# VectorE's all-tile operations move into the next loop's program, GpSimd clears, and blocks join without GpSimd's drain

**Profiler page.** One profiled execution on the slowest core, in us unless ns is written; L12 is line 12 of the kernel. 1 busy time (PEld: TensorE's weight loads), 2 busy tenths in 40 slices (PEclk: granted clock), 3 DMA queues, 4 the chain that ended last, 5 costly groups with the idle time before them and its releaser, 6 DMA issues. The chain is left out here.

```text
span 4907.3 us, 71446 instructions
## 1 busy us (share of the span) xinstructions
PE 2007.1 (41%) x10811; PEld 1637.8 (33%) x10811; DVE 3364.5 (69%) x12428; ACT 1351.9 (28%) x3531; POOL 2804.3 (57%) x2891
## 2 busy tenths in 40 slices
PE   1000000000024445244444434443488798787884
PEld 1000000000024444223333223333367476576674
DVE  6651888898878888766666666666566565666664
ACT  0210111111113333211111001111156465465563
POOL 1465656566237777147777067776067376474673
PEclk9999999999965555565555655555699899898996
DMA  1011333333124444133333133333066365464562
GB/s 39 21 9 30 47 45 45 44 45 45 19 49 94 94 94 94 41 86 104 105 104 105 35 91 105 105 104 88 33 185 179 94 188 150 121 188 109 164 182 46
DMA packets 458116, 432.56 MB, mean 88 GB/s; under 512 B 285203, under 2 KB 362796, under 8 KB 457427
## 3 DMA queue, kind: packets, MB, share of 16 engines
q0 software_dynamic: 117728, 289.15, 24.6%
q1 hardware_dynamic: 340214, 141.76, 11.9%
HBM read 377.66 MB, written 52.93 MB: 88 GB/s over the span
## 5 line engine op out<-in xcount | busy, mean ns | idle before, releaser
L1660 POOL DMA_INDIRECT rows<-table,sources x1344 | 1299.9, 967 | 843.6 <-issue 396.7
L1708 PE MATMUL ps<-pv,ident 128*128 128x136 f32 (+1 forms) x2688 | 716.0, 446 | 1038.4 <-DVE pv L1809 1037.5
L1708 PEld LDWEIGHTS ps<-pv,ident 128*128 128x128 f32 x2688 | 611.3, 326 | 1138.9 <-DVE pv L1809 1138.9
L2536 POOL DMA_INDIRECT rows<-table,sources x768 | 738.3, 961 | 429.0 <-issue 252.7
L1078 POOL DMA_INDIRECT stage<-table,slot x520 | 503.9, 969 | 325.7 <-DMA slot<-slots 158.6
L899 PE MATMUL ps<-ident,htile 128*128 128x128 f32 x150 | 29.2, 340 | 1322.3 <-ACT htile L874 1316.2
L899 PEld LDWEIGHTS ps<-ident,htile 128*128 128x128 f32 x150 | 22.2, 177 | 1329.7 <-ACT htile L874 1317.7
L1673 ACT ACTIVATE pv<-dif 128x16 f32<-128x16 f32 x336 | 77.9, 232 | 1393.8 <-DVE dif L1797 1393.4
L1775 DVE TENSOR_TENSOR prod<-rows,stage 128x512 f32<-128x512 f32 x224 | 155.1, 692 | 364.1 <-issue 250.0
L2554 PE MATMUL ps<-stage,query_now 128*128 128x400 f32 x768 | 306.6, 526 | 98.0 <-ACT query_now L2648 98.0
L2437 DVE TENSOR_TENSOR prod<-rows,stage 128x512 f32<-128x512 f32 x192 | 133.0, 693 | 176.9 <-issue 148.9
(11 more groups left out here) (505 smaller groups left out, 5695.1 us busy)
## 6 DMA issues: line engine op xcount, KB each, us to landing
x_all<-edge_bias SPq DMA_DIRECT2D x192, 400.0 KB
rows<-table,sources POOLq DMA_INDIRECT x2112, 2.8
edge_bias<-stage SPq DMA_DIRECT2D x28, 800.0 KB
table<-stage SPq DMA_DIRECT2D x150, 128.0 KB
sources<-source_ranks SPq DMA_DIRECT2D x528, 2.0 KB
stage<-table,slot POOLq DMA_INDIRECT x520
slot<-slots SPq DMA_DIRECT2D x336, 4.0 KB, 1.7
slot<-slots SPq DMA_DIRECT2D x192, 2.0 KB
```

The source lines that it names most:

```text
L1660: G.indirect_dma_start(out=rows[:, j, r, 0:table.shape[1]], out_offset=None, in_=table, in_offset=bass.IndirectOffsetOnAxis(ap=sources[:, ...
L1708: mm = nc.tensor.matmul(ps[:, j % 2, 0:W], ident[:, :], pv[:, j, r, 0:W], start=(r == 0), stop=(r == RANKS - 1))
L2536: G.indirect_dma_start(out=rows[:, j, r, 0:table.shape[1]], out_offset=None, in_=table, in_offset=bass.IndirectOffsetOnAxis(ap=sources[:, ...
```

**Old kernel.**

| what | value |
|---|---|
| median of 3 runs | 4894.7 us (4887.84 to 4898.49) |
| profiled execution, its time and span | 4909.14 us, 4907.3 us |
| busy: VectorE, GpSimd, TensorE, ScalarE | 69%, 57%, 41%, 28% |
| VectorE, clearing of `acc` (128x3400), 3 times | 2.89 us each |
| GpSimd, clearing of `acc` in `attend` (128x3400), 3 times | 2.93 us each |
| GpSimd, addition on `h_all` in `attend` (128x512 and others), 21 times | 1.15 us each |
| VectorE's idle time at the joins that were looked at | 0.32 to 0.55 us |
| a load of 4 KB by SyncE's queue, from issue to landing | 1.7 us |
| first weighted loop: last row of its projection, first step, last sum | 2119.59 us, 2150.90 us, 2722.79 us |
| a dense layer's first block of bias scores is read | 3574.37 us |

**Computes.**

```python
# L2: transformer convolution, per layer, h of [n, 128], 4 heads of C = 32
q, k, v = (h @ Wq + bq), (h @ Wk + bk), (h @ Wv + bv)          # each [n, HEADS, C]
e = (edge_attr @ We).reshape(-1, HEADS, C)
alpha = einsum('ehc,ehc->eh', q[tgt], k[src] + e) / sqrt(C)
a = segment_softmax(alpha, tgt)
out = segment_sum((v[src] + e) * a[..., None], tgt)
x_r = h @ Wskip + bskip
beta = sigmoid(concat([out, x_r, out - x_r]) @ Wbeta)
h = relu(batchnorm(beta * x_r + (1 - beta) * out)) + h

# L3: per layer
Q, K, V = h @ WQ + bQ, h @ WK + bK, h @ WV + bV
attn = segment_softmax(sum(Q[dst] * K[src], -1) / sqrt(128), dst)
h = layernorm(h + segment_sum(attn[:, None] * V[src], dst) @ WO + bO)
```

**Change tried.** The three kinds of edit: nearly every block gets `no_gpsimd_drain=True`, so that GpSimd executes no drain where the block ends. Clearing the sums becomes GpSimd's work, at the start of the projection's block. The six operations over all tiles leave `project` and become `opening`, the first that VectorE does in `attention`'s block. In `project_dense` the addition of the bias on `h_all` also becomes GpSimd's, group by group behind the transposes.

```diff
-        with nc.Block() as block:
+        with nc.Block(no_gpsimd_drain=True) as block:
...
-        def project(src, weight, bias, dst_of, cols, table=None, width=0, afterwards=(), plus=None,
-                    dst=None):
+        def project(src, weight, bias, dst_of, cols, table=None, width=0, plus=None, dst=None, clear=False):
...
-                    for n, step in enumerate(afterwards):
-                        if n == 0:
-
-                            dve.wait_ge(evacuated, base + GROUP + T)
-                        vec_op(step())
-
...
+                if clear:
+                    @block.gpsimd
+                    def _(pool):
+                        clear_sums(pool)
+
+                if table is not None and table is not out:
...
-        def attention(table, width, heads, kind, loads, att_dst=None):
+        def attention(table, width, heads, kind, loads, att_dst=None, opening=()):
...
                 @block.vector
                 def _(dve):
+                    for do in opening:
+                        vec_op(do())
                     n, before = turns_of(dve)
...
-        clear_sums = (lambda: V.memset(acc[:, :], 0.0),
-                      lambda: V.memset(run_max[:, :, :], UNSET))
+        def clear_sums(pool):
+            pool_did.did(G.memset(acc[:, :], 0.0))
+            pool_did.did(G.memset(run_max[:, :, :], UNSET))
+            pool_did.need(pool, pool_did.n)
...
-                    afterwards=clear_sums + (
+                    clear=True)
+            attention(tables[2 + l], W2, HEADS, "weighted",
+                      into_L2(l + 1) if l + 1 < L2_LAYERS else into_L3(0) + [
+                          (v_out[:, 0:D], a["L3_gnn_bO"][0].partition_broadcast(P))],
+                      opening=(
 
                         lambda: V.tensor_tensor(ta[:, :, :], cols2[:, :, 2 * D:3 * D], spread(We, 1, T), ALU.mult),
                         lambda: V.tensor_reduce(qe[:, :, :], heads_of(ta[:, :, :]), X, ALU.add),
...
                         lambda: V.tensor_tensor(tb[:, :, :], skip, spread(col[:, 1, :], 1, T), ALU.mult),
                         lambda: V.tensor_reduce(gate2, tb[:, :, :], X, ALU.add)))
...
-                    for step in afterwards:
-                        vec_op(step())
+
+                @block.gpsimd
+                def _(pool):
+                    clear_sums(pool)
+                    for g in range(GROUPS):
+                        part = h_all[:, g * GROUP:(g + 1) * GROUP, :]
+                        pool.wait_ge(group_transposed, first_group + g + 1)
+                        pool_did.did(G.tensor_tensor(part, part, spread(v_out[:, 0:D], 1, GROUP), ALU.add))
+                    pool_did.need(pool, pool_did.n)
...
-        project_dense(0, table_of(0), clear_sums + (
-            lambda: V.tensor_tensor(h_all[:, :, :], h_all[:, :, :], spread(v_out[:, 0:D], 1, T), ALU.add),))
+        project_dense(0, table_of(0))
```

More of the change, by code:

```diff
@@ L611, in _ @@
                 vec_op(V.tensor_copy(per_tile[:, :, :].rearrange("p k t -> p (k t)"), ps[:, 2, 0:7 * T]))
+                pool_did.need(dve, pool_did.n)
                 vec_op(V.tensor_copy(item_f[:, :], item_i[:, :]))
@@ L952, in _ @@
                         out_stored.need(pool, out_stored.n)
-                elif table is not None:
+                if clear:
[3 more added lines that the diff above has]
+                if table is not None and table is not out:
                     @block.sync
@@ L1965, in program @@
                         lambda: V.tensor_reduce(gate2, tb[:, :, :], X, ALU.add)))
-            attention(tables[2 + l], W2, HEADS, "weighted",
-                      into_L2(l + 1) if l + 1 < L2_LAYERS else into_L3(0) + [
-                          (v_out[:, 0:D], a["L3_gnn_bO"][0].partition_broadcast(P))])
             vector_block(
@@ L2038, in program, with project_dense @@
         late_free, late_summed, late_merged = sem("late_free"), sem("late_summed"), sem("late_merged")
-        def project_dense(l, table, afterwards):
+        def project_dense(l, table):
             first_tile, first_group = l * T, l * GROUPS
```

**Effect.** The edit saved 0.98% of the run time.

The changed kernel takes 4849.23 us (median of 4 runs, 4845.38 to 4852.34) against 4895.82 us of the kernel before (4 runs): a ratio of 0.9902, 95% interval 0.989 to 0.9914, which is 48 us (42 to 54).

The account below looks back on a forecast made before the run. The prediction took the gathers to set the weighted loops' pace, so an earlier first gather brings the end forward. Gains of 32, 5 and 3 us, 40 us off 4894.7, gave 4855 us, range 4841 to 4870.

Parts of the forecast that it names:

- The weighted layers: Two weighted layers: the first gather starts 16 us earlier in each and brings the end forward, 32 us together.
- the forecast's way to the other side: VectorE's wide operations and GpSimd's descriptor writing slow each other, stalling the four-item ring; about 4897 us; slower had chance 0.02.
- VectorE being late: Weighted loop's start: operations run until about 2137 us, rows come at 2134.8; VectorE 2 us late, regained by shorter steps.
- The forecast's 574 us for the 112 items: Weighted loop: gathers set the pace, 967 ns each and 0.30 us of issue, 5.1 us per item, about 574 us.
- The dense layers' first projection: Before the dense layers: the program ends when its last store lands, near 3564.5 instead of 3569.53 us, 5 us.
- the worth of the drain: Joins between programs, 0.3 to 0.5 us each: the drain is probably a small part, 3 us in all.
- the sum of 32 + 5 + 3: Whole kernel: two weighted layers 32 us, dense layers' projection 5 us, drain 3 us; 40 us off 4894.7.

**Why the prediction was right, and where two of its terms were off.**

The time fell into the forecast range and near its middle: 4855 us was forecast and 4849.23 us measured, 40 us of gain against 47. Two terms missed in opposite directions.

- **Main cause: VectorE's work no longer stands between the last tile and the loop.** With the operations and the clearing moved and every drain left in, the kernel took 4853.87 us, a ratio of 0.992 to before, 39 us of the 48 (interval 32 to 46; its trace shows 36 us in the stages that the move touches). The profile shows the path: in the first weighted layer the first gather came 22.7 us after the last store's issue and now comes 7.3 us after it, in the second 22.6 and 5.6 us. With the six operations alone put back at the projection's end the layers are 10.6 and 9.7 us longer again, and the kernel takes 4864.71 us.
- **The weighted layers gave 27 us and not 32.** The forecast carried 16 us per layer from the first gather to the loop's end. The first gathers did come 15.4 and 17.0 us sooner, but the layers end only 14.3 and 12.8 us sooner. The larger part of the loss is one gather in each loop, the fifth, which takes 3.16 and 3.55 us instead of 0.95 because it starts during VectorE's product of two arrays: 2.2 and 2.6 us. With a sum of the same length in that product's place it takes 0.95 us and the layers are 3.5 and 3.7 us shorter. In the eight kernels that were traced the loops with such a slow gather took 581.7 to 584.2 us from their first gather on, those without one 578.6 to 580.8 us. Loops of one kind differ by up to 2.5 us, and the rest of the loss is of that size.
- **This was the forecast's way to the other side, at a sixth of its feared size.** The fear was that wide operations and gathers hold each other up for the whole 14.7 us. Of the operations that ran beside gathers only the product of two arrays does so; the gathers that start beside the two sums over one array (3.48 and 3.49 us) take 0.94 or 0.95 us. The price put on this fear, about 4897 us, does not come out of its own terms: 16 us sooner and 14.7 us held, in each of two layers, leave 2.6 us of gain, about 4892 us.
- **VectorE being late cost nothing that shows**, as forecast, though it was later: about 5 us and not 2, if the rows land 8.3 us after the first gather as they did before. Its first step starts only 2.4 us after its last operation, which the forecast left out. Its operations end at 2132.66 us and the first step starts at 2135.01, counted from the last store's issue only 10.5 us sooner than before (20.5 instead of 31.0 us). The layer still ends 14.3 us sooner, nearer to the gather's lead of 15.4 us: the gathers set the end, not VectorE's start. The forecast's 574 us for the 112 items was a little short: its own 967 ns and 0.30 us give 568 us, and from the first gather to the first operation after the loop it was 580 us, before and after alike but for the slow gather.
- **The dense layers' first projection gave what was forecast**: 5 us expected, 5.6 us in five of the six traces with the move (30.2 to 30.3 us instead of 35.9) and 3.9 us in the sixth (32.0 us), because the stores' landing and not VectorE's addition now ends it.
- **The step that failed is the worth of the drain, put at 3 us for all joins.** It was sized on VectorE's idle time at a few joins, 0.3 to 0.55 us, and taken to be small because GpSimd mostly idles there. At those the drain costs nothing; without it they are even 0.05 to 0.07 us longer (0.33 to 0.40, 0.55 to 0.60 us). It is paid at four others above all: after the block that gathers the records (VectorE idle for 26.3 us with it, 20.8 without) and between the dense loops (three waits of 7.5 us with it, 3.6 us without), 17 us in the traces. At a fifth join, after a scatter by GpSimd, it costs 2.1 us, and of the 5.5 us won ahead of that scatter the scatter itself loses 1.5 us again. Taking out the drain alone made the kernel 14 us faster (ratio 0.9972, interval 0.9962 to 0.9982), and putting it back in the dense loops alone brought their waits back to 22.6 us. None of the idle times that the forecast was sized on came from these joins.

So the sum of 32 + 5 + 3 became 27 + 5.6 + 14 to 17, which is 47 to 50; measured 48 by the ratio. That the forecast was this near owes something to the 5 us lost and the 11 us or more gained in the terms it had wrong.

What stays open: what GpSimd's drain does in those 4 to 5.5 us. In the four places GpSimd's last instruction had ended 8 to 10 us before the next program began with the drain, and 4 to 5 us without; at the fifth, 5.4 and 3.2 us. After the weighted loops it had ended 11 us before, and the drain was hidden. But after the scatter of the ranked nodes the next program begins 5.6 us behind GpSimd's last issue with and without it, and with every drain left in the first dense loop begins 7.2 us behind GpSimd's last addition while the others begin 8.2 us behind it, so a fixed time behind the last instruction is not the whole of it. Open too is how much of the 5.5 us at the join after the records reaches the end: with the drain put back there alone the kernel took 4845.49 us, no more than the changed kernel, but an interval of 7 us to either side cannot show 5 us. Nor is it settled whether the drain also lengthens the long loop over hyperbolic messages: from VectorE's start behind the records to the loop's end it took 906 and 908 us in the two executions with all drains and 898 to 905 us in the six without them in that stretch.

**What to carry to other kernels.**

When programs follow one another with a join between them, look for the engine whose last operation ends each program, and ask for every operation on it whether the next program's first transfer needs its result; what is only needed by the first computing step can run while the first gathers fly. Price a join where the engine in question was busy shortly before it, not where it idled: the same drain was worth nothing at most joins, 4 to 5.5 us at four and 2 us at a fifth. And place operations that read two arrays away from the time in which GpSimd issues gathers that set the pace; sums over one array beside them were free here.

**What the runs showed of the hardware.**

- A gather issued by GpSimd that starts during VectorE's product of two SBUF arrays (3.49 us) is held until that product ends. In all eight loops with the product beside the gathers in the four kernels that have it there, the gather takes over 3 us; in the two of the changed kernel it ends 0.8 us after the product (2129.96 after 2129.14, 2819.27 after 2818.44 us). One loop, of the kernel with the drain back in the dense loops, has the fourth gather held and not the fifth, because there the fourth starts during the product: the place in the queue is not the cause. Short products do the same: in the changed kernel's weighted loops three gathers start well inside a step's product of 0.69 us, and each ends 0.81 or 0.82 us after it. A sum over one array of 3.49 us does not hold a gather: 0.95 us. The Trainium skill, "SBUF — State Buffer", section "Who interferes with whom", says that a VectorE instruction with two SBUF inputs contends with a GpSimd instruction that reads SBUF, and one with a single input outside the two-port modes does not; the trace agrees, with 3.16 against 0.95 us.
- GpSimd clears 128x3400 in 2.93 us where VectorE took 2.89 us, and adds 128x640 in 1.54 us, beside TensorE's and ScalarE's work without a mark on the path.
- A join between programs without the drain is 0.05 to 0.07 us longer than one whose drain is hidden: VectorE idles 0.41 instead of 0.34 us after the weighted loops.
